# One projection for the mix, decay and beta heads of a gated delta-rule attention, with the decay rows spread over the channels by SBUF transfers

### What is the reference?

```python
q = silu(short_conv(x @ Wq, conv_q)); k = ...; v = ...      # 256 columns each
mix_inp = silu(short_conv(x @ Wmix, conv_mix))              # Wmix [256, 4]
beta  = sigmoid(x @ Wb)                                     # Wb   [256, 4]
gamma = sigmoid(x @ Wdec)                                   # Wdec [256, 4]
o_d, S = delta_rule_chunkwise(silu(q), silu(k), v, beta)    # beta scales a token's k and v
# per head and channel, token by token:
s = gamma[t] * s + (1 - gamma[t]) * v[t]                    # the exponential average, ema
mix = sigmoid(mix_inp + mix_bias)
out = rms_norm((1 - mix) * o_d + mix * ema) @ Wo            # then x + out, layer norm, two layers
```

### What does the change do?

- The three per-head weights are put into one 128-column weight `wH`: mix at columns 32 to 35, decay at 64 to 67, beta at 96 to 99, zero elsewhere. One projection "h" of 128 rows replaces "g" (256 rows of widened decay) and "b" (mix rows, and beta with tokens as rows).
- ScalarE's tanh of the decay and beta rows goes into a tile `bd`. For each pair, SyncE then issues four transfers from SBUF to SBUF, each reading one decay row and writing it to 64 channels of `gth`. They stand in SyncE's queue between the weight loads. `gth` is then scaled by VectorE as before.
- Beta comes to token rows by two turns of `bd` on TensorE, into a bank of the ring of three that the products use; VectorE scales it from there.
- TensorE's turns of q and k no longer wait for the average; only those of the average do.
- The load of the third pair's tokens is moved ahead of the tables, and the order strings of all engines are new.

```diff
-        wbeta = fb("wbeta", [P, 2, AH])
-        wmix = fb("wmix", [P, 2, AH])
-        wdec = fb("wdec", [P, 2, AH])
-        wdecw = fb("wdecw", [P, 2, D])
+        wheads = fb("wheads", [P, 3, 2, AH])
+        wH = fb("wH", [P, 2, P])
...
-        p_uses = [(w, x) for w in range(PAIRS) for x in (("k", "v", "g", "q", "b") if full(w) else ("k", "v", "g", "b"))]
+        p_uses = [(w, x) for w in range(PAIRS) for x in (("k", "v", "h", "q") if full(w) else ("k", "v", "h"))]
...
-            t_uses += [(w, 1, "mix")] if full(w) else []
+            t_uses += [(w, 1, "beta")] + ([(w, 1, "mix")] if full(w) else [])
...
-                    pe.wait_ge(decay_folded, 1)
-                yield from project(w, "g", [wdecw[:, :, f * P:(f + 1) * P] for f in range(2)])
+                    pe.wait_ge(heads_placed, 1)
+                yield from project(w, "h", [wH[:]])
...
-                if full(w):
-                    for k in range(2):
-                        pe.matmul(bank[0:AH, T2:2 * T2], wmix[:, k, :], xT[:, k, w * T2:(w + 1) * T2], start=(k == 0), stop=(k == 1))
-                for b in range(2):
-                    for k in range(2):
-                        mm = pe.matmul(bank[:, b * AH:(b + 1) * AH], xT[:, k, w * T2 + b * P:w * T2 + (b + 1) * P], wbeta[:, k, :],
-                                       start=(k == 0), stop=(k == 1))
-                mm.then_inc(*proj.full.by(w, "b"))
-                yield
...
+                pe.wait_ge(*bd_ready(w))
+                turn((w, 1, "beta"), [(b, bd[g][:, of_pair(b)]) for b in range(2)])
+                yield
...
-                pe.wait_ge(*s1_ready(w, "v"))
-                pe.wait_ge(*ema_ready(w, 1))
                 for b in range(2):
                     turn((w, b, "raw"), [(f, s2[:, f, of_pair(b)]) for f in range(4 if gives(w, b) else 2)])
                     yield
+                    pe.wait_ge(*s1_ready(w, "v"))
+                    if gives(w, b):
+                        pe.wait_ge(*ema_ready(w, 1))
...
-            dve.tensor_copy(wdecw[:].rearrange("p k (h d) -> p k h d", h=AH), wdec[:].unsqueeze(3).broadcast_to([P, 2, AH, DA]))\
-                .then_inc(decay_folded, 1)
+            dve.tensor_copy(wH[:].rearrange("p k (s c) -> p s k c", s=4)[:, 1:4, :, 0:AH], wheads[:]).then_inc(heads_placed, 1)
...
-                dve.wait_ge(*gth_ready(w))
+                dve.wait_ge(spread[g], 16 * AH * (w // 2 + 1))
...
-                dve.wait_ge(*bth_ready(w))
+                dve.wait_ge(*prod.full(w, 1, "beta"))
                 dve.wait_ge(*floor_ready(w - 1))
-                dve.tensor_scalar(beta[:], bth[g][:], 0.5, 0.5, ALU.mult, ALU.add).then_inc(*beta_ready.by(w))
+                dve.tensor_scalar(beta[:].rearrange("p (b h) -> p b h", b=2),
+                                  prod.bank(w, 1, "beta")[:, 0:2 * P].rearrange("p (b c) -> p b c", b=2)[:, :, BETA_AT:BETA_AT + AH],
+                                  0.5, 0.5, ALU.mult, ALU.add).then_inc(*beta_ready.by(w))
...
-                act.activation(gth[g][:], proj.bank(w, "g")[:].rearrange("p (f k) -> p f k", f=2), ACT.Tanh, scale=0.5)\
-                    .then_inc(*gth_ready.by(w))
+                act.wait_ge(*prod.full(w - 2, 1, "beta"))
+                own = slice(DECAY_AT, BETA_AT + AH)
+                act.activation(bd[g][own, :], proj.bank(w, "h")[own, 0:T2], ACT.Tanh, scale=0.5).then_inc(*bd_ready.by(w))
...
-                act.activation(bth[g][:], bank[:, 0:2 * AH], ACT.Tanh, scale=0.5).then_inc(*bth_ready.by(w))
...
+            def spread_decay(w):
+
+                sp.wait_ge(*bd_ready(w))
+                sp.wait_ge(*inn_ready(w - 2))
+                for h in range(AH):
+                    f, e = h // 2, h % 2
+                    sp.dma_start(gth[w % 2][e * DA:(e + 1) * DA, f, :],
+                                 bd[w % 2][DECAY_AT + h:DECAY_AT + h + 1, :].unsqueeze(1).broadcast_to([1, DA, T2])).then_inc(spread[w % 2], 16)
...
             load_xT(1)
+            load_xT(2)
             load(tables[:], a["tables"], weights, 16)
+            spread_decay(0)
             load_wA(2, "Wq", weights)
...
-            for w in range(2, PAIRS):
+            load_xT(3)
+            spread_decay(1)
+            for w in range(4, PAIRS):
                 load_xT(w)
             load(X[:].rearrange("p (w d) -> p w d", d=D), a["x"].rearrange("(w p) d -> p w d", p=P), rows_loaded, 16)
+            spread_decay(2)
             load_small(sp, a, t)
             load_front(sp, a, t)
+            spread_decay(3)
             load_early_rest(sp, a, t)
+            for w in range(4, PAIRS):
+                spread_decay(w)
```

More of the change, by code:

```diff
@@ L51 @@
 WH = 2 * AH
+DECAY_AT, BETA_AT, MIX_AT = 64, 96, 32
 N_TABLES = (NLEV - 1) * QP + HP + P
@@ L178, in layers @@
         gate = fb("gate", [P, T2])
+        bd = [fb(f"bd{g}", [P, T2]) for g in range(2)]
         s2 = fb("s2", [P, 4, T2])
@@ L186, in layers @@
         halves = fb("half", [P, 2 * AH])
-        bth = [fb(f"bth{g}", [P, 2 * AH]) for g in range(2)]
         beta = fb("beta", [P, 2 * AH])
@@ L241, in layers @@
         pre_ready = signal("pre", [(w, x) for w in range(PAIRS) for x in ("k", "v") + (("q",) if full(w) else ())])
-        gth_ready = signal("gth", pairs_of)
-        bth_ready = signal("bth", pairs_of)
+        bd_ready = signal("bd", pairs_of)
+        spread = [sem(f"spread{g}") for g in range(2)]
         prem_ready = signal("prem", full_pairs)
@@ L286, in layers @@
             signal(x, outputs) for x in ("xs", "st", "mv", "ve", "rstd", "x"))
-        p_uses = [(w, x) for w in range(PAIRS) for x in (("k", "v", "g", "q", "b") if full(w) else ("k", "v", "g", "b"))]
+        p_uses = [(w, x) for w in range(PAIRS) for x in (("k", "v", "h", "q") if full(w) else ("k", "v", "h"))]
         def p_readers(use):
             w, x = use
[L293 to L296, removed]
+            if x == "h":
+                return [(bd_ready, (w,)), (prem_ready, (w,))]
             return [(pre_ready, use)]
@@ L310, in t_readers @@
             w, b, x = use
+            if x == "beta":
+                return [(beta_ready, (w,))]
             if x == "mix":
@@ L325, in layers @@
         wk_loaded, wv_loaded, taps_loaded, heads_loaded, weights = (sem(x) for x in ("wk", "wv", "taps", "heads", "weights"))
-        decay_folded, folded, zeroed = (sem(x) for x in ("decay_folded", "folded", "zeroed"))
+        heads_placed, folded, zeroed = (sem(x) for x in ("heads_placed", "folded", "zeroed"))
         xT_loaded = [sem(f"xT_loaded{w}") for w in range(PAIRS)]
         rows_loaded = sem("rows_loaded")
-        N_WEIGHTS = 8
+        N_WEIGHTS = 7
         N_FOLDED = 2
@@ L333, in layers @@
         warm_ready = sem("warm")
-        N_ZEROED = 9
+        N_ZEROED = 12
         ORDER_PE = (
[L340 to L346, removed]
+            "PPPPPPPMPPPPMPMMPMPMPMPMMEPMPMPDMPMDMDMPDMDMPDMDMPDMDMPDPDMEDEPEMDPMDEMEDEMEDPPEDMEPDMMDPMEEMDPDMDEP"
+            "MDEEPEMMDEDEMDEMPDEDMMEDEPDMPDPMEDEMEDMEDMEMDEDEMDEDEPEEDEDMPEMMPDMDEDMEDPPMEDEMEDPMPEMEEDMPEDDMPEME"
+            "EEDDMPDMDDEDMEDEEDEMEDEMEEDDMDMDEMDEMDEEMEMDDEMEMEEDEDEDEMEDEMDMDMDMDEMEDEEDMMEDEMEEfEfEDEDEDEEDfDff"
+            "DfDfDEDEDEfEfDEffaffEaaEEEafEfEEaffaaEEffaEaaaEEEfaafmfamfmfmfamamfaammaaammafmfammfafmfamaaaaaammfm"
+            "aamfmffammfmafamaaaaamamffmmafmmfafmafmamaaaaaffamfammfammfmmafmamamaafamafmmafmamfmafmafmfamaamfaaa"
+            "fmamamfammfmfmamaffaaaaammamamfamfmmfmmamafaamfaaafmmaamfmafmmafmamaafmfmaaammmaamamamaammaaammmmmmm"
+            "mmmmm"
@@ L347, in layers @@
         )
         ORDER_DVE = (
[L349 to L353, removed]
@@ L354, in layers @@
-            "aamamamafmffaffaafmaaamamaaaffmafmammamafaffamaafmfaafamaammammamafaafafmaffmafaamaammamamamafaaffmf"
-            "afaamfamaaamaaammmaamafmfafaffaamfamamaaomammaamamafaaaafffmfamfmaomamamamamaaaaaamammommmmmmmmo"
+            "AAAAMAAAAAAAMAAAAAMPMMMAAMAAMAAAAAAADAADAMAMAADADMMAMDMMDAMAEDAAAADAAAAMMAADADADMDDEAEMAEMDMEDMMDAAA"
+            "AAAEAAAEADEEEMAEADDEEMEAEEAEMEDMEDMEADAMMDDAEMDAEAEAEAEAAEDAEAEEAAAEADEMMDEEMADMDEDMEAEMDMDAAAEDEAMA"
+            "EAEDAEAEADEAEAEDMEEAEEAAMMAEMEMMDEMDAMDAMEDEEEMDAEAEAEDAAEAAEMDEAEEAAMDEDMADAMEDEEADMAAEEDEMDMEMADEE"
@@ L356, in layers @@
+            "MEMEDMAMAAEEAEEAADEMAADMAMAMEEAEDDADMADEEMEMDMEEDMEMMEDEEMEDEEEMMMMEEDEDDfDffEDDEEDEEEffEEDffDffEEaE"
+            "EEaafffafafEaEfaEaaaaEEEaEEfEfEfEfafEfEaEaEaaamamammaafmaffmafffmaamammaaamamaamafaaffaafmamffaamaaa"
+            "mamamafmafmfaafaffmamaamaaaffmafmaamaamamfafafamaffmfaamaamammmmaaamffafaaafmafafmaamammamamfafaafmf"
+            "aaamffamaaamaaammamamamaafffmfaafafmamaoamamamamamfaffaaaffamfammamaammamamaaaaaaomammmmmmmmommo"
         )
         ORDER_ACT = (
-            "PPAPAPAAPAAPAAPPMAMPMPPAMAPAPAPMMAMMAMPMAPADDMPMDDMPAAADDAMPAMMDMDAMAMMPPDADPDAEDADMEPPMDDPMPEAEAMAD"
@@ L359, in layers @@
[L359 to L363, removed]
```

(53 more changed lines are left out.)

### Where does the old version spend its time?

How to read it: one execution, slowest core, us unless ns; L and a number is a source line. 1 busy time by engine, 2 the same in 40 slices (tenths; PEclk the granted TensorE clock), 3 DMA queues, 4 the chain that set the end, 5 groups by cost and what they waited for, 6 DMA issues and landing times.

```text
span 535.2 us, 14989 instructions; the slowest of 8 cores (527.9 to 535.2 us)
## 1 busy us (share of the span) xinstructions
PE 474.4 (89%) x5611; PEld 351.4 (66%) x5611; DVE 370.3 (69%) x1037; ACT 312.0 (58%) x810; POOL 245.4 (46%) x337
## 2 busy tenths in 40 slices
PE   7898999989988867888888898999999999999964
PEld 6776676766766655654565576776777766867853
DVE  2758668796897689655678657777678687594532
ACT  1776877869896394534553356656556555655401
POOL 1227444464553346657659342463455353454121
PEclk9889999999998599999999899999999999999888
DMA  7773000000000002100000800000000000000000
GB/s 154 165 191 114 29 2 2 2 2 2 2 3 1 4 1 67 41 9 2 2 2 1 322 2 1 2 1 1 3 2 0 4 1 2 1 10 4 11 10 10
DMA packets 18266, 15.87 MB, mean 30 GB/s; under 512 B 9150, under 2 KB 17044, under 8 KB 18196
## 3 DMA queue, kind: packets, MB, share of 16 engines
q1 hardware_dynamic: 17108, 14.65, 9.8%
q10 hardware_dynamic: 1088, 0.27, 0.3%
HBM read 14.40 MB, written 0.52 MB: 28 GB/s over the span
## 4 chain that ended last, share of the span: by engine, by line
PE 33%; issue 12%; POOL 8%; DVE 5%; ACT 2%; POOLq 0%; DVEq 0%; ACTq 0%
PE a_projected L1530 8%; PE a_Q L1654 4%; PE a_Q L1666 4%; PE a_Z L1654 3%; POOL f_rc L2029 2%; PE a_turned L1564 2%; PE a_Q L1618 2%; PE a_turned L1576 2%; PE a_Q L1591 2%; POOL f_qk L2035 1%; PE a_Q L1603 1%; PE a_projected L1541 1%; PE a_Z L1657 1%; POOL a_rn L1131 1%; POOL a_ro L1166 1%
## 5 line engine op out<-in xcount | busy, mean ns | idle before, releaser
L1940 ACT ACTIVATE f_E<-f_masked,f_nmax 128x192 f32<-128x192 f32 (+1 forms) x88 | 38.9, 444 | 15.8 <-DVE f_nmax L1751 15.6
L479 PE MATMUL a_projected<-a_xT,a_wA 128*128 128x256 f32 x160 | 44.4, 419 | 2.3 <-DMA a_wA<-in_Wk_dram 2.2
L1530 PE MATMUL a_projected<-r_wqkv,f_xT 128*128 128x512 f32 x80 | 40.4, 632 | 2.5 <-ACT f_xT L1896 2.5
L2024 POOL TENSOR_TENSOR f_rn<-f_rf,r_nhalf 128x8 f32<-128x8 f32 x24 | 40.2, 1673 | 2.0
L2029 POOL TENSOR_TENSOR f_rc<-f_rc,f_rs 128x512 f32<-128x512 f32 x24 | 30.4, 1268 | 14.2 <-DVE f_rs L1737 13.9
L479 PEld LDWEIGHTS a_projected<-a_xT,a_wA 128*128 128x128 f32 x160 | 30.9, 206 | 8.2 <-DMA a_xT<-in_xT_dram 2.4
L1751 DVE CUSTOM_DVE_ANT_0 f_masked<-r_mask,a_turned 128x192 f32<-128x192 f32 (+1 forms) x88 | 27.1, 349 | 13.0 <-PE a_turned L1564 12.8
L1045 ACT ACTIVATE a_TG<-a_Q 128x512 f32<-128x512 f32 x40 | 24.0, 600 | 18.0 <-PE a_Q L585 17.4
L1904 ACT ACTIVATE f_sq<-a_projected 128x512 f32<-128x512 f32 (+1 forms) x24 | 14.3, 597 | 32.8 <-PE a_projected L1530 27.0
L1530 PE MATMUL a_projected<-f_wqkv,f_xT 128*128 128x512 f32 (+1 forms) x68 | 32.3, 597 | 0.1
L593 PE MATMUL a_Q<-a_TG 128*64 128x128 f32 x160 | 26.7, 292 | 6.2 <-ACT a_G L1047 5.5
(11 more groups left out here) (230 smaller groups left out, 1426.0 us busy)
## 6 DMA issues: line engine op xcount, KB each, us to landing
a_xT<-in_xT_dram SPq DMA_DIRECT2D x8, 256.0 KB, 9.0
r_wqkv<-in_wqkv_dram SPq DMA_DIRECT2D x1, 1536.0 KB, 9.7
f_wqkv<-in_wqkv_dram SPq DMA_DIRECT2D x1, 1536.0 KB
r_w<-in_w_dram SPq DMA_DIRECT2D x1, 1364.0 KB
f_w<-in_w_dram SPq DMA_DIRECT2D x1, 1364.0 KB
r_X<-in_x_dram SPq DMA_DIRECT2D x1, 896.0 KB, 9.4
r_rope<-in_rope_dram SPq DMA_DIRECT2D x1, 896.0 KB, 11.7
r_w<-in_w_dram SPq DMA_DIRECT2D x1, 640.0 KB
```

Source lines behind the costliest of these rows:

```text
L479: mm = pe.matmul(proj.bank(w, x)[:, f * T2:(f + 1) * T2], tile[:, k, :], xT[:, k, tokens], start=(k == 0), stop=(k == 1))
L1530: mm = pe.matmul(bank[rows_in_front(l, w), :], xT[:, k, given_columns(l, w, w * W + 1 - k)], wqkv[l][:, k, part * INNER:(part + 1) * INNER ...
L1940: e = act.activation(E[g % 2][own, j, :], masked[g % 2][own, j, :], ACT.Exp, scale=-1.0, bias=nmax[own, h:h + 1], accum_out=psum_e[own, h: ...
L2024: pool.tensor_tensor(rn[:, part, :], rf[:, part, :], nhalf[:, 0:FH], ALU.pow).then_inc(*rn_ready.by(l, w, part))
```

### How long did it take before?

| | before |
|---|---|
| median of three runs | 536.13 us (534.65 to 537.28) |
| profiled execution | 537.14 us |
| its span, slowest core | 535.2 us (the 8 cores: 527.9 to 535.2) |
| mean granted TensorE clock of that core | 0.964 |
| PE busy | 474.4 us (89%) |
| PE weight load busy | 351.4 us (66%) |
| VectorE busy | 370.3 us (69%) |
| ScalarE busy | 312.0 us (58%) |
| GpSimd busy | 245.4 us (46%) |

### Did it help?

The edit cost 4.7% of the run time.

| | before | after |
|---|---|---|
| median of four runs | 536.7 us (534.65 to 537.48) | 562.3 us (559.28 to 566.26) |
| profiled execution, its slowest core | 537.14 us, 535.2 us | 566.26 us, 564.5 us |
| middle core (mean of the 4th and 5th of the 8 spans) | 530.4 us | 553.9 us |
| TensorE busy, slowest core | 474.4 us | 473.0 us |

The ratio is 1.047, with a 95% interval of 1.042 to 1.052: slower by 25.6 us, where 11 us less was forecast.

A forecast was written before the change was run, and what follows sets the result against it. TensorE was taken as the fullest engine up to 160 us, then the attention recurrence as the pace. Removing 30.8 us and adding 8.9 and 3.8 saves 18.1; 60 per cent, 11 us, gives 525 us, range 512 to 537.

The forecast's parts named there:

- Step 1: TensorE up to 160 us: 18.1 us less work net, of which about 60 per cent, 11 us, reaches the end.
- Step 2: SyncE's queue, among loads until 40 us: four decay transfers a pair; a late one stalls VectorE's fixed order; no size.
- the sum that gave 525 us: Whole kernel: 536 us less 11 us, the share of TensorE's 18.1 us saving counted to reach the end.
- Step 3: VectorE: late copies, turns stall it 3 us a pair, 24 against 18 saved, 542 us; chance of any slower end 0.11.
- Step 4: Feed-forward layers behind the attention: moved forward whole, with no change of length counted.

### Why was the prediction wrong?

The measured outcome, 25.6 us slower (ratio 1.047), has three parts, read from the middle of the eight cores, which lost 23.5 us. The largest is the transfers: with the decay constant and no transfers the attention ended 8.8 us earlier (295.6 against 304.4 us). The new orders of the engines cost 6.4 us in the layers (6.1 by the run that set them back). And 7.7 us remain in the attention with no transfers at all, although TensorE has about 18 us less to do there; the saved work brought nothing to set against the rest. These parts are medians of the eight cores of one execution each, good to about 3 us, the layers' to about 1 us.

**Step 1: the saved matmul time was forecast to reach the end by 60 per cent, 11 us. This step failed.** Its terms were right: the new projection took 8.8 us and the beta turns 3.3, against 8.9 and 3.8. But a TensorE that is busy 36 or 37 of 40 us was read as the limit, with VectorE next at 33.2 us from 120 to 160 us. The same row has ScalarE at 36.2 us beside TensorE's 36.4, so TensorE was not the one full engine of that stretch. With only the decay projection narrowed in the old kernel, old orders, no transfers, 8.9 us less work, the attention ended 6.3 us *later* (294.2 against 287.9 us), and the time at 1.2 GHz in it rose from 11.9 to 30.7 us. With dead matmuls, whose results nobody reads, in the place of the saved ones it ended at 288.2 us with 17.1 us at 1.2 GHz, and the kernel took 537.6 us against 536.9 before, a ratio of 1.002. So taking out the 8.9 us gained nothing there that can be seen, and the lower clock that came with the emptier TensorE cost about 6 us.

The Trainium skill, "TensorE: Matmul & The Clock Gate", section "HAM oscillation — how this bites in real kernels", describes a kernel in which waits between short groups of matmuls bring the clock down again and again, and counts half of the time at 1.2 GHz as lost. By that count, an estimate, the 13.6 us more at 1.2 GHz (30.7 less 17.1) would be 6.8 us; this case's traces show 6.0 (294.2 less 288.2).

**Step 2: the transfers were seen as a risk, of late copies in every pair, and the sum that gave 525 us had no term for them. This failed too.** They cost 8.8 us. VectorE waited for one of them once in the whole run, 7.2 us for the first pair (7.1 to 7.3 us on the eight cores); no wait of VectorE for a later pair's transfers is in the record. The trace of the first pair, one core, and its view of the DMA engines from 16 to 26 us:

```profile
20.66 2.54 SPq L1171 DMA_DIRECT2D a_woA<-in_Wo_dram  x1
...
26.01 0.43 DVE L733 TENSOR_SCALAR a_gam<-a_gth 128x512 f32<-128x512 f32 x1 [7.21 <-DMA a_gth<-a_bd]
...
27.07 0.63 ACT L984 ACTIVATE a_th<-a_s 128x512 f32<-128x512 f32 x1 [5.06 <-DVE a_s L738]
...
30.49 0.90 PE L509 MATMUL a_turned<-r_ident,a_s 128*128 128x128 f32 x3 [6.77 <-DVE a_s L768]
```

```profile
DMA  8794949939689688956959679398885798769999
GB/s 45 29 33 16 41 16 33 33 12 37 20 29 33 21 29 29 37 16 21 37 20 33 20 25 41 12 33 29 29 29 20 25 49 78 86 111 193 295 340 328
```

The stall goes on from VectorE to ScalarE (5.06 us) and TensorE (6.77 us), and with TensorE's stop the granted clock of this core fell: it was 0.60 over 26 to 30 us and 0.55 over 30 to 34 us, after 1.00 up to 26. The engines of the DMA are busy, but only some 28 GB/s are moved until 24 us, and then, with ordinary loads, over 300. A 1,024-byte packet of a load takes 46 ns, one of these transfers about 495 ns (medians of the trace's packets). The four transfers of a later pair, alone on the DMA engines, show the size without other traffic:

```profile
DMA  0000000595948959597795959949497762200000
GB/s 0 0 0 0 0 0 12 32 44 18 35 15 29 82 18 38 20 29 23 23 44 18 32 18 29 35 15 44 15 32 23 23 29 15 53 0 0 0 0 0
```

This is 100 to 114 us: 256 packets of 1,024 bytes (262 KB) from 102.4 to 112.0 us, 27 GB/s. The Trainium skill, "SBUF — State Buffer", section "Door 1: The DMA port swizzle", says that the port of a DMA access depends on the partition, puts partitions 64 to 67 on one port, and gives about 27 GB/s for one port. The four decay rows are read from partitions 64 to 67; this case's 27 GB/s agrees. A run that put the rows on partitions of different ports wasn't made, so that the port is the reason is not shown here by itself.

Of the 8.8 us about 3 are VectorE's wait and about 5 the rest: with the transfers made but not waited for by VectorE, the attention ended at 301.1 us, between 295.6 without and 304.4 with them. What the rest consists of is not shown. In the old kernel the same transfers into a tile that nobody reads made the attention 10.2 us later, but in part for another reason: SyncE issued nothing from 4.2 to 15.5 us, since the first of them had to wait for ScalarE, so the third pair's tokens behind them were asked for at 26.8 us instead of 9.0, and TensorE stood still for them for 3.4 to 7.5 us. The changed kernel loads these tokens ahead of the transfers and has no such stop of TensorE.

**Step 3: the strongest way to a slower end was given as stalls of VectorE in all eight pairs, 24 us against 18 saved, 542 us.** The side was the right one, the mechanism was not: one stall, slow traffic behind it, a saving worth nothing, and 6.4 us in the layers. The measured 562.3 us lies beyond the 542 and outside the range of 512 to 537 us.

**Step 4: the layers were taken as moved whole. This failed too.** They took 249.9 us and not 243.5, with the same count of matmuls. In every run with the new orders they took 249.6 to 250.6 us and in every run with the old ones 243.2 to 243.8, whatever was done in the attention. With nothing but the layer part of the orders set back in the changed kernel they took 243.8 us; the attention's last write came 2.5 us later there, within what it moves from one execution to the next, so 3.3 us were gained on the middle core.

**What stays open.** The 7.7 us without transfers. In the old kernel, under its old orders, narrowing the decay projection alone cost 6.3 us with 30.7 us at 1.2 GHz; the changed kernel without transfers had 30.7 us too. So the clock of an emptier TensorE may be most of the 7.7 us, and the new attention orders need not have a part; neither is shown. With the narrow projection and its transfers under the old orders the attention ended at 305.6 us, as late as in the changed kernel (304.4). Beta's new route is not the cause: with beta constant and its turns left out the attention ended at 301.1 us, not earlier. One run speaks against the clock as a simple account: with four dead matmuls a pair in the complete changed kernel the time at 1.2 GHz fell from 42.7 to 29.0 us and the attention still ended 6.3 us later. But these stood ahead of the projection that the decay and its transfers wait for, so they delayed these as well. Dead matmuls in the changed kernel without transfers, or the changed kernel under the old attention orders, would part the two; neither was run.

### What carries over to other kernels?

An engine at 90% busy is not a limit until a wait for it ends last: take work out of it alone and look at where the stage ends, and count what an emptier TensorE loses by its clock, since 8.9 us less work made a stage 6.3 us longer here. A broadcast by DMA from one SBUF row ran at 27 GB/s, so it has to be counted from its packets (here 0.5 us for each of 1,024 bytes, on 16 DMA engines at a time) and not from its bytes at load speed, and the first use, with nothing to hide it, comes first. A transfer that has to wait for a result also holds back every load behind it in its issuing engine's queue: the third pair's tokens left at 26.8 us instead of 9.0 in one of the kernels here. When a change brings new instruction orders, time the orders by themselves: here they cost 6 us in layers that the change does not touch.

### What did the runs show of the hardware that was not expected?

- Matmuls whose results nobody reads made a kernel faster, with less time at 1.2 GHz (17.1 us against 30.7): the middle core took 531.5 us with them and 536.3 us without.
- Packets of 1,024 bytes took 46 ns from HBM and about 495 ns when all of a transfer's packets read the same SBUF row, and they kept the 16 DMA engines at mostly four to nine tenths busy for 9.6 us per pair while 262 KB moved.
- On two of the eight cores of the changed kernel all compute engines stood still for 4.4 and 4.7 us near 70 us. On the slowest core, in TensorE's rows, it falls between two matmuls of one group that have no wait between them:

```profile
68.47 0.30 PE L569 MATMUL a_Q<-r_ident,a_S 128*128 128x128 f32 x1 [0.60 <-ACT a_X L1040]
68.50 3.31 SPq L1186 DMA_DIRECT2D a_gth<-a_bd  x4
69.10 0.42 DVE L824 TENSOR_TENSOR a_L<-a_KK,a_tables 128x256 f32<-128x256 f32 x1
71.85 2.35 SPq L1302 DMA_DIRECT2D r_mask<-in_mask_dram  x1
74.18 0.37 PE L569 MATMUL a_Q<-r_ident,a_S 128*128 128x128 f32 x1 [5.41 <-issue]
```

"issue" says that the profile shows nothing that TensorE waited for. It coincides with an issue of decay transfers. Later than 31 us, stops of this kind of over 2.5 us are also in two other kernels with transfers (3.1 and 2.6 us, one core each) and in none of the five without; no run isolates it, and its cause is open. It may account for part of the slowest core's distance from the middle (564.5 against 553.9 us). The other core that has it is one of the two in the middle, so up to about 2 us of the 553.9 may be this stop (an estimate from its 4.4 us).
